# Layer 1's sliding-window attention: heads padded to 32 rows, values to 32 columns, the value bias folded into the output bias

## The edit

Queries and keys: the weight matrix is copied once into `wqk1`, each head's 16 columns followed by 16 columns of zero, so that four heads are one product of 128 columns, and the scores contract over 32 rows a head (16 of them padding). Values: a head takes 32 columns (16 values, the ones, 15 zeros) where it took 17. The value bias is no longer added in the projection: since each row of probabilities sums to one after the division, it is worth `bv1 @ wp1`, which is computed once, with `bp1` added, as `bpo1`, and takes the place of `bp1` in the output projection. GpSimd prepares the padded weights and the constants at the start of the stage, and sets only the halo columns of `k1` to zero.

```diff
--- before.py
+++ after.py
@@ -153,7 +153,7 @@
             "wq": [P, H0 * DH0], "wk": [P, H0 * DH0], "wv": [P, H0 * DH0], "wo": [P, NF, P],
             "bo": [1, P],
             "Ws0": [P, 8], "bs0": [8, 1], "b2_0": [8, P],
-            "wqkv1": [P, 3 * P], "bqk1": [P, 4], "bv1": [1, P], "wp1": [P, P], "bp1": [1, P],
+            "wqkv1": [P, 3 * P], "bqk1": [P, 4], "bv1": [P, 1], "wp1": [P, P], "bp1": [1, P],
             "wqk2": [P, 2 * P], "bqk2": [P, 2], "wvT2": [P, 16, P], "bv2": [P, 16],
             "wo2": [P, 16, P], "bo2": [1, P], "lam": [P, 4, 16],
             "rw2": [P, 16], "rb2": [16, 1], "b2_2": [16, P],
@@ -230,7 +230,8 @@
         used[0] = 0
         q1, k1 = part(2 * TP, 2, TP), part(2 * XW, 2, XW)
 
-        v1 = [part(2 * NT * H1 * (DH1 + 1), 2 * NT * H1, DH1 + 1) for _ in range(2)]
+        VC = 32
+        v1 = [part(2 * NT * H1 * VC, 2 * NT * H1, VC)]
         p1 = part(2 * 16 * P, 2, 16, P)
         pT1 = part(2 * 16 * P, 2, 16, P)
         assert used[0] <= masks_at
@@ -238,6 +239,8 @@
         OT1 = part(4 * P)
         o1, oT1 = part(2 * P, 2, P), part(2 * P, 2, P)
         nm1, rs1 = part(2 * 16, 2, 16), part(16)
+        v1.append(part(2 * NT * H1 * VC, 2 * NT * H1, VC))
+        wqk1, bpo1 = part(16 * 32, 16, 32), part(P)
         assert used[0] <= AREA - NTT * P
 
         used[0] = 0
@@ -349,7 +352,8 @@
             + group("tok", [(W[k][:, :], a[k]) for k in ("tokW", "tokv")])
             + group("attn0", [(W[k][:], a[k]) for k in ("wq", "wk", "wv", "wo", "bo")])
             + group("mix0", [(W[k][:], a[k]) for k in ("Ws0", "bs0", "b2_0")])
-            + group("attn1", [(W[k][:], a[k]) for k in ("wqkv1", "bv1", "wp1", "bp1")]
+            + group("attn1", [(W[k][:], a[k]) for k in ("wqkv1", "wp1", "bp1")]
+                    + [(W["bv1"][:], a["bv1"].rearrange("o p -> p o"))]
                     + [(W["bqk1"][32 * j:32 * j + DH1, 2 * i:2 * i + 2],
                         a["bqk1"][(4 * i + j) * DH1:(4 * i + j + 1) * DH1, :]) for i in range(2) for j in range(4)])
             + group("attn2", [(W[k][:], a[k]) for k in
@@ -706,6 +710,9 @@
 
 
             pe.wait_ge(loaded["attn1"], n_loads["attn1"])
+            opened(accs[0])
+            mm(accs[0].t[0:1, 0:P], W["bv1"][:, :], W["wp1"][:, :], True, False)
+            filled(accs[0], mm(accs[0].t[0:1, 0:P], ones[:, 0:1], W["bp1"][:, :], False, True), ("bpo1",))
             pe.wait_ge(consts_ready, 4)
 
             def project1(b):
@@ -713,19 +720,16 @@
                 for what in range(2):
                     for i in range(2):
                         opened(wide[i])
+                        heads = wqk1[:, 8 * what + 4 * i:8 * what + 4 * i + 4, :].rearrange("p a c -> p (a c)")
                         for half in range(2):
-                            for c in range(4):
-                                w = (what * H1 + 4 * i + c) * DH1
-                                ins = mm(wide[i].t[32 * c:32 * c + DH1, half, 0:HALF], W["wqkv1"][:, w:w + DH1],
-                                         xs(b, half * HALF, HALF))
+                            ins = mm(wide[i].t[:, half, 0:HALF], heads, xs(b, half * HALF, HALF))
                         filled(wide[i], ins, ("A1" + "qk"[what], b, i))
                 for q in range(3):
                     ring = accs[q % 2]
                     opened(ring)
                     for j in range(4):
-                        o = ring.t[:, j * P:(j + 1) * P]
-                        mm(o, xT[:, b, 64 * (4 * q + j):64 * (4 * q + j) + P], W["wqkv1"][:, 2 * P:3 * P], True, False)
-                        ins = mm(o, ones[:, :], W["bv1"][:, :], False, True)
+                        ins = mm(ring.t[:, j * P:(j + 1) * P], xT[:, b, 64 * (4 * q + j):64 * (4 * q + j) + P],
+                                 W["wqkv1"][:, 2 * P:3 * P])
                     filled(ring, ins, ("A1v", b, q))
 
             def scores1(s, w):
@@ -746,7 +750,7 @@
                             for j in range(2):
                                 r0 = 32 * (2 * w + j)
                                 ins = mm(wide[w].t[64 * side:64 * side + 64, j, (2 * u + i) * P:(2 * u + i + 1) * P],
-                                         q1[r0:r0 + DH1, i, q0:q0 + 64], k1[r0:r0 + DH1, i, q0:q0 + P],
+                                         q1[r0:r0 + 32, i, q0:q0 + 64], k1[r0:r0 + 32, i, q0:q0 + P],
                                          False, u + i == 2)
                 filled(wide[w], ins, ("S1", s, w))
 
@@ -774,7 +778,7 @@
                         for side in range(2):
                             g, q0 = 2 * (2 * pr + u) + side, (2 * u + i) * P + 64 * side
                             for c in range(4):
-                                ins = mm(accs[0].t[32 * c:32 * c + DH1 + 1, q0:q0 + 64], v1[b % 2][:, g * H1 + 4 * i + c, :],
+                                ins = mm(accs[0].t[32 * c:32 * c + VC, q0:q0 + 64], v1[b % 2][:, g * H1 + 4 * i + c, :],
                                          pT1[:, s % 2, 4 * c + 2 * u + i, 64 * side:64 * side + 64])
                 filled(accs[0], ins, ("O1", s))
 
@@ -794,10 +798,12 @@
 
             def out_proj1(s):
                 moved("OT1", s)
+                if s == 0:
+                    moved("bpo1")
                 opened(accs[1])
                 for u in range(2):
                     mm(accs[1].t[:, u * P:(u + 1) * P], oT1[:, u, :], W["wp1"][:, :], True, False)
-                    ins = mm(accs[1].t[:, u * P:(u + 1) * P], ones[:, :], W["bp1"][:, :], False, True)
+                    ins = mm(accs[1].t[:, u * P:(u + 1) * P], ones[:, :], bpo1[0:1, :], False, True)
                 filled(accs[1], ins, ("Y1", *divmod(s, NP1)))
 
             norm_turn("A1", 0)
@@ -1195,9 +1201,15 @@
                     gather_results(m, 0)
                 if layer == 1:
                     pl.wait_ge(stage_done, 3)
+                    pl.wait_ge(loaded["attn1"], n_loads["attn1"])
+                    pl.memset(wqk1[:, :, DH1:32], 0.0)
+                    pl.tensor_copy(wqk1[:, :, 0:DH1], W["wqkv1"][:, 0:2 * P].rearrange("p (a d) -> p a d", d=DH1))
                     for o in v1:
+                        pl.memset(o[:, :, DH1 + 1:VC], 0.0)
                         pl.memset(o[:, :, DH1:DH1 + 1], 1.0)
-                    pl.memset(k1[:, :, :], 0.0).then_inc(consts_ready, 1)
+                    for x0 in (0, HALO + TP):
+                        ins = pl.memset(k1[:, :, x0:x0 + HALO], 0.0)
+                    ins.then_inc(consts_ready, 1)
                 for what, b in NORMS:
                     if what[1] == str(layer):
                         rsqrt()
@@ -1399,6 +1411,8 @@
 
 
             act.wait_ge(loaded["attn1"], n_loads["attn1"])
+            act.wait_ge(stage_done, 3)
+            evac(accs[0], ("bpo1",), bpo1[0:1, :], accs[0].t[0:1, 0:P])
             act.wait_ge(consts_ready, 4)
             def project1(b):
                 for i in range(2):
```

## What the kernel has to compute

```python
# x: (B, S, 128), after the layer norm; HEADS = 8, HD = 16, HALF = 32
def _sliding_window_attn(q, k, v):
    scale = Dh ** (-0.5)
    offsets = list(range(-HALF, HALF + 1))
    for o in offsets:
        s = jnp.einsum('bhsd,bhsd->bhs', q, jnp.roll(k, -o, axis=2)) * scale
        s = jnp.where(valid[None, None, :], s, -jnp.inf)     # 0 <= pos + o < S
        scores.append(s)
    p = jax.nn.softmax(jnp.stack(scores, axis=-1), axis=-1)
    for idx, o in enumerate(offsets):
        out = out + p[..., idx:idx + 1] * jnp.roll(v, -o, axis=2)
    return out

qkv = (x @ W_qkv + b_qkv).reshape(B, S, 3, HEADS, HD)
q, k, v = jnp.transpose(qkv, (2, 0, 3, 1, 4))
attn = jnp.transpose(_sliding_window_attn(q, k, v), (0, 2, 1, 3)).reshape(B, S, 128)
return attn @ W_proj + b_proj
```

## Where the time went without the edit

| | |
|---|---|
| time, median of 3 (lowest, highest) | 2089.47 us (2087.96, 2096.02) |
| the profiled execution: time; span | 2101.72 us; 2099.9 us |
| granted TensorE clock, mean of the span | 0.855 |
| TensorE busy (weight loads, which overlap it) | 1735.9 us, 83% (1292.5 us, 62%) |
| VectorE, ScalarE, GpSimd busy | 1125.1, 785.4, 457.4 us |

### Its profile

The page is one execution under the profiler, slowest core; times in us unless marked ns, Lnnn a source line. Parts: engine busy times, 40 slices in busy tenths (PEclk is TensorE's granted clock), DMA queues, the critical chain, the costliest instruction groups (busy, mean ns, idle before and its releaser), DMA issues. The chain is left out here.

```text
span 2099.9 us, 35836 instructions
## 1 busy us (share of the span) xinstructions
PE 1735.9 (83%) x12790; PEld 1292.5 (62%) x12790; DVE 1125.1 (54%) x2984; ACT 785.4 (37%) x1975; POOL 457.4 (22%) x443
## 2 busy tenths in 40 slices
PE   4999898998995969999495998299575688999984
PEld 2676675675673855677383666189554535689753
DVE  2574674674666333444434877844355622469644
ACT  2453453453451434333122433045321222279610
POOL 3000000000000441100142000246453113334434
PEclk8999999999997887777695988599867798799996
DMA  8000000000001120010222200112211300012201
GB/s 196 1 1 1 9 2 1 9 1 1 9 2 49 46 48 10 9 39 9 58 58 74 81 8 15 32 50 71 53 31 27 112 8 0 6 38 68 51 24 49
DMA packets 84019, 71.21 MB, mean 34 GB/s; under 512 B 13560, under 2 KB 71995, under 8 KB 83465
## 3 DMA queue, kind: packets, MB, share of 16 engines
q1 hardware_dynamic: 73929, 48.58, 8.3%
q0 software_dynamic: 9920, 20.34, 4.4%
HBM read 50.57 MB, written 18.31 MB: 33 GB/s over the span
## 5 line engine op out<-in xcount | busy, mean ns | idle before, releaser
L420 PE MATMUL accs<-shared 128*64 128x128 f32 (+5 forms) x5066 | 429.9, 275 | 53.6 <-DVE shared L1918 26.0
L420 PE MATMUL wide<-shared 128*128 128x128 f32 (+2 forms) x3104 | 434.3, 377 | 29.3 <-ACT shared L1288 22.1
L420 PEld LDWEIGHTS accs<-shared 128*64 128x64 f32 (+3 forms) x5066 | 382.2, 156 | 82.8 <-issue 39.3
L420 PEld LDWEIGHTS wide<-shared 128*128 128x128 f32 (+2 forms) x3104 | 299.3, 193 | 107.7 <-issue 44.6
L1288 ACT ACTIVATE shared<-wide,nm 128x746 f32<-128x746 f32 x240 | 209.8, 879 | 243.5 <-DVE nm L1780 218.8
L1188 POOL TENSOR_TENSOR rstd<-ve,nhalf 128x6 f32<-128x6 f32 x35 | 46.8, 1337 | 1131.6 <-DVE ve L1654 1119.4
L1164 POOL DMA_INDIRECT shared<-xs,idx x172 | 190.0, 1105 | 293.9 <-PE turn L662 120.1
L1780 DVE TENSOR_REDUCE nm<-wide 128x1 f32<-128x746 f32 x192 | 170.5, 930 | 144.7 <-PE wide L420 144.5
L1288 ACT ACTIVATE shared<-wide,shared 128x128 f32<-128x128 f32 x564 | 158.5, 376 | 127.1 <-PE wide L420 81.9
L542 PE MATMUL turn<-ident,shared 128*128 128x128 f32 x1152 | 171.9, 287 | 8.0 <-DVE shared L1759 6.6
L1288 ACT ACTIVATE shared<-turn 128x512 f32<-128x512 f32 (+4 forms) x230 | 112.9, 491 | 175.4 <-PE turn L478 85.1
(11 more groups left out here) (294 smaller groups left out, 2377.4 us busy)
## 6 DMA issues: line engine op xcount, KB each, us to landing
ys<-shared SPq DMA_DIRECT2D x172, 64.0 KB, 1.7
shared<-in_L2w SPq DMA_DIRECT2D x32, 256.0 KB, 5.6
xs<-xn SPq DMA_DIRECT2D x14, 384.0 KB, 2.8
shared<-in_L3w SPq DMA_DIRECT2D x20, 256.0 KB, 5.9
shared<-in_L0w SPq DMA_DIRECT2D x16, 256.0 KB, 4.9
shared<-in_L1w SPq DMA_DIRECT2D x16, 256.0 KB, 4.5
shared<-xs,idx POOLq DMA_INDIRECT x172
w_sh<-in_sh SPq DMA_DIRECT2D x1, 2304.0 KB
```

The source lines that it names most:

```text
L420: return pe.matmul(o, l, r, start=start, stop=stop)
```

## A guess before measuring

The prediction took TensorE to bound the kernel in layer 1's attention. Its terms, -27 (bias products) + 4 (wider value loads) - 18 (clock), summed to -41 us, giving 2048 us, range 2015 to 2068.

## Timing with the edit

The kernel now needs 2.9% less time.

The changed kernel takes 2028.3 us (median of 4, 2027.65 to 2040.65), the kernel before on the same chip 2092.47 (2087.96 to 2096.02): a ratio of 0.9708, 95% interval 0.9665 to 0.9752. The ratio is of the means, of which the one long run after is a part; it stands for about 61 us less, while the medians lie 64 apart. The profiled execution after took 2027.65 us with a span of 2025.9.

The account below looks back on a forecast made before the run.

Parts of the forecast that it names:

- TensorE bounds the stage: Layer 1's attention: TensorE is the bound, busy 218.78 of 229.10 us, against 95.26 for VectorE and 85.82 for ScalarE.
- The bias products are worth 27 of their 29.8 us: Value projection: removing the 48 one-row products takes 27 us of their 29.8 off the end, as nothing else fills the gaps.
- The query and key projections cost the same as one full product: Query and key projections: four heads already run side by side in 23.2 us, so issue time hardly changes.
- Wider value loads cost 4 us: Value products: loading 32 columns for 17 may add a quarter of the 17.0 us covered by 768 instructions, 4 us.
- The clock rises to about 0.84 and gives 18 us: Remaining 189 us: mean clock rises from 0.74 to about 0.84, worth 22 us, of which waits take back about 4.
- GpSimd's longer start lies under the wait for the gathered rows: Start of the stage: GpSimd's longer preparation is hidden by the wait for the gathered rows; no cost was added.
- the worst case: Clock stays, value loads double their 17 us, first norm delayed, bias time returns as evacuation waits: 2101 us; chance of slower 0.04.

## Afterwards

### Why the forecast of 2048 us held, and where its sum was off

The main cause: the 48 value-bias products, which contract over a single row, cost far more than their own time. Folded away alone, without any padding, they give 48 of the 61 us (2041.33 us, 0.9773 of before); put back into the changed kernel with all its padding they take everything back (2088.55 us, 0.9994 of before). They cost in two ways. First, they set all products of the value projection apart, the full ones too: at full clock a product came every 0.415 us with one-row products between, every 0.223 with the same products made over 128 rows, and 12 full products alone take 2.90 us, 0.242 each with the end of the last one counted. At full clock a value projection thus goes from 24 x 0.415 = 10.0 us to 2.90, for four sequences 4 x 7.1 = 28 us. Second, the clock: in each of the four projections it fell to 1.2 GHz with TensorE recorded as busy 4.00 of 4.00 us, and stayed there into the steps behind. With 128-row products it did not fall there, and the kernel took 2049.7 us, 38.9 less than with one row: 96 products x 0.192 = 18 us of that is the closer spacing, and the other 20 are put down to the clock. In the same way 33 of the 61 us are left for the clock, 20 of them with the fold alone (48 - 28) and 13 through the padding. These are remainders; no run measured the clock by itself.

*TensorE bounds the stage.* Right: by the profiles, of which that of before was a long one, its busy time fell by 76.6 us and the stage by 70.3, with the work of the other engines unchanged.

*The bias products are worth 27 of their 29.8 us.* The number came close to the 28 us above, but in part by luck. At full clock the one-row products themselves account for 48 x 0.415 = 20 us; the other 8 come from the full products between them, which the forecast put at nothing (by the profiles their 96 instructions went from 29.6 to 11.6 us, a part of it by the clock). And its 29.8 us already held time at the lower clock. The forecast took the spacing of 0.42 us as the price of any product of 128 columns. The rows it rested on did not show full products without a one-row product between, but the same trace did, in layer 0's mixture just before the stage, where eight instructions, four products of this shape, took 759.37 - 758.47 = 0.90 us, 0.225 a product:

```profile
758.47 1.06 PE L420 MATMUL wide<-shared 128*128 128x128 f32 x8
759.37 2.92 PE L420 MATMUL accs<-shared 128*128 x24
```

*The query and key projections cost the same as one full product.* Right: 23.2 us before, 23.5 after, 23.0 as four padded products side by side.

*Wider value loads cost 4 us.* Wrong by its whole size: that group took 17.0 us before, 14.0 after, and 13.9 with 17 columns put back; the difference is clock. At full clock a step's value products take 1.10 us with 32 columns and 1.09 with 17, and the kernel with 17 columns took 2028.99 us.

*The clock rises to about 0.84 and gives 18 us, through the one-row products and the padding together.* This is the term that was mis-sized: the mechanism was right, but the clock rose to 0.94 and was worth some 33 us. No row gave the 0.84; with 0.94 the forecast's own formula says 189 x (1 - 0.74/0.94) = 40 us before waits. Of the two causes named, the padding does nothing without the fold (2088.55 us); with it, it gives about 13 us (2041.33 to 2028.3). Undoing the scores' 32 rows alone takes 13.8 us back by the medians, 8 by the ratios to the kernel before, which go by means (2042.06 us, stage clock 0.83), so the scores are the likeliest carrier, though the intervals of the two ratios overlap (0.9717 to 0.978 against 0.9665 to 0.9752). The narrow projections alone cost 9.7 us by the medians and 5 by the ratios, through one more fall of the clock, whose cause was not settled.

*GpSimd's longer start lies under the wait for the gathered rows.* Wrong by 1.8 us: VectorE's first combine, which adds the gathered rows, waits for the constants that GpSimd writes. From the start of the last gather to that combine it took 774.49 - 771.56 = 2.93 us before, and 776.93 - 772.21 = 4.72 after.

The sum was -41 us and the measured change -61: the clock gave some 15 us more than the 18 that were forecast, and the 4 us of cost that were added did not come. The range held this because it reached 33 us below the forecast. The 2101 us of the worst case do not follow from its terms: the one that had a price, 17 us, would alone have led from 2089 to 2106.

The Trainium skill's page "TensorE: Matmul & The Clock Gate", in the section "Why this matters for your kernels", tells to avoid gaps in which TensorE idles, since these bring the lower clock back. This case's trace agrees in part. In the kernel after, the clock fell in one step between projections, behind a window in which TensorE was busy 1.71 of 4.00 us, while a like window later (1.92) brought no fall (start and end, length, busy time of TensorE, its weight loads, VectorE, ScalarE and GpSimd; granted clock; DMA):

```profile
797.30:801.30 4.00, 1.71 (x55) 1.27 (x50) 3.62 (x10) 3.99 (x15) 0.00 (x0) 1.00 0.00 0
801.30:805.30 4.00, 3.53 (x38) 2.42 (x32) 3.93 (x17) 2.00 (x9) 2.04 (x2) 0.58 0.01 2
...
837.30:841.30 4.00, 1.92 (x38) 1.20 (x30) 3.93 (x15) 2.43 (x9) 3.00 (x3) 1.00 0.05 14
841.30:845.30 4.00, 3.72 (x80) 2.98 (x81) 2.95 (x6) 3.04 (x11) 3.09 (x4) 1.00 0.18 54
```

In the value projections of before, however, the clock fell with no idle time on record, at 4.00 us busy of 4.00. Since the ends of products are modelled, whether the array paused between products 0.415 us apart is open. The same page, in "LDWEIGHTS (loading the stationary operand)", says that a load's time goes by columns and not by rows. The trace agrees: the shortest loads of 128 columns lasted 181 ns with one row and 186 with 128 rows.

### What to carry to other kernels

A bias added by a product over one row is not priced by its own duration: look at the spacing of the products on either side of it and at the granted clock behind it. Where the bias passes through a linear step, fold it into a later bias; here that was worth 48 us, in a stage that took 236 in its profile. Where it cannot be folded, a product over 128 rows with zeros in 127 of them was still 39 us cheaper than the one-row product, and padding rows cost no time of their own; once the value projection's one-row products were gone, they seem to have kept the clock up, for some 13 us, with intervals that just meet.

### What the runs showed of the hardware that was not expected

- Products over 1 and over 128 rows in alternation are 0.415 us apart (two instructions each, 128 columns, full clock); over 128 rows each, 0.223 us, with weight loads of the same length (0.29 and 0.30 us a pair). The loads begin together with their product in the first case, 0.11 us ahead of it in the second; why was not shown. The output projection, which still alternates so, shows 0.42 us after the change too (843.20, 843.62, 844.03 us).
- The granted clock fell to 1.2 GHz with TensorE recorded as busy throughout, in every value projection with one-row products (four of four in the kernel before and in the padded kernel with the bias back), and in no value projection without them, in six runs' traces.
- Scores over 16 or 32 rows take the same 1.10 us for 32 instructions at full clock, yet the stage's mean clock was 0.83 with 16 and 0.94 with 32.
